# Decoder layer on eight cores: first keys in two contraction steps, second weight piece ahead of most context tiles

### What is the reference?

```python
qkv = x @ qkvw + qkvb                                # 32 heads of 16
x = layernorm(x + softmax(q k^T / 4) v @ ow + ob)    # self attention
q = rmsnorm(x) * ln_w @ wq.T                         # 32 heads
k, v = ctx @ wk.T, ctx @ wv.T                        # 8 heads, each for 4 query heads
x = layernorm(x + softmax(q k^T / 4) v @ wo.T)       # cross attention
g, u = x @ gate.T * gs, x @ up.T * us                # int32 weights, 1792 wide
x = layernorm(x + (silu(g) * u) @ down.T * ds)
```

### What was edited?

Once the first half of x and of the key weights is split, two new steps contract chunks 0 and 1 of keys 0 and 1 into their two PSUM banks; the steps "keys" 0 and 1 then add chunks 2 and 3 only. The number of matmuls stays as it was. The two halves of the query weights become steps of their own, after keys 0 and after keys 1, where they stood together before keys 0. The context weights and the first context splits move from behind keys 1 to behind keys 3. SyncE issues the first half of the query weights ahead of the first two context tiles, and the second ahead of the next two; the broadcast of the value bias moves behind the context weights.

```diff
--- before.py
+++ after.py
@@ -65,13 +65,13 @@
 QST_DMAS = 2 * TERMS + TERMS
 
 
-def triple(nc, out, lhs, rhs):
+def triple(nc, out, lhs, rhs, first=True, end=True):
 
     last = None
     for n, ((ah, al), (bh, bl)) in enumerate(zip(lhs, rhs)):
-        nc.tensor.matmul(out, ah, bh, start=n == 0, stop=False)
+        nc.tensor.matmul(out, ah, bh, start=first and n == 0, stop=False)
         nc.tensor.matmul(out, ah, bl, start=False, stop=False)
-        last = nc.tensor.matmul(out, al, bh, start=False, stop=n == len(lhs) - 1)
+        last = nc.tensor.matmul(out, al, bh, start=False, stop=end and n == len(lhs) - 1)
     return last
 
 
@@ -164,7 +164,7 @@
 
 
 
-    steps = [("inputs", 0), ("weights", 0, 0), ("inputs", 1), ("weights", 0, 1), ("weights", 1)]
+    steps = [("inputs", 0), ("weights", 0, 0), ("half_keys", 0), ("half_keys", 1), ("inputs", 1), ("weights", 0, 1)]
     taken = 0
     reduced = 0
     queried = 0
@@ -230,8 +230,9 @@
             early_queries()
         steps.extend([("weigh", b, n, 2), ("weigh", b, n, 3)])
 
-    steps += [("keys", 0), ("keys", 1), ("ctx_weights",)] + [("split", n) for n in range(SPLIT_AHEAD)]
-    steps += [("keys", 2), ("keys", 3), ("queries", 0), ("weights", 2)] + [("queries", m) for m in range(1, CH)]
+    steps += [("keys", 0), ("weights", 1, 0), ("keys", 1), ("weights", 1, 1), ("keys", 2), ("keys", 3), ("ctx_weights",)]
+    steps += [("split", n) for n in range(SPLIT_AHEAD)]
+    steps += [("queries", 0), ("weights", 2)] + [("queries", m) for m in range(1, CH)]
     steps += [("values", 0), ("scores", 0, 0)] + [("values", b) for b in range(1, BATCH)]
     for b in range(BATCH):
         if b > 0:
@@ -482,18 +483,19 @@
                 load_half(h, pieces[0][:, rows, :])
             sp.dma_start(bqk_b[:, :], bqk).then_inc(qk_const_in, 16)
             sp.dma_start(mask[:, :], head_mask).then_inc(qk_const_in, 16)
+            for h in range(2):
+                load_half(half_of(1, h), pieces[1][:, 2 * h:2 * h + 2, :])
+                for n in range(2 * h, 2 * h + 2):
+                    load_ctx(n)
+            load_half(CTX_HALF, wkvT)
             sp.dma_start(bv_b[:, :], bv.partition_broadcast(SEQ)).then_inc(const_in, 16)
-            for n in range(CH):
-                load_ctx(n)
-            load_weights(1)
-            load_half(CTX_HALF, wkvT)
             sp.dma_start(bout_b[:, :], bout.partition_broadcast(SEQ)).then_inc(const_in, 16)
             sp.dma_start(lnw_b[:, :], lnw.partition_broadcast(SEQ)).then_inc(const_in, 16)
             load_x(0)
             load_x(1)
             units_sent = 0
             for step, *at in schedule:
-                if step == "weights" and at[0] + 1 < len(pieces) and at[0] > 0:
+                if step == "weights" and at[0] + 1 < len(pieces) and at[0] > 0 and at[1:] != [0]:
                     load_weights(at[0] + 1)
                 elif step == "inputs" and at[0] == 1:
                     for n in range(CH, CF):
@@ -547,15 +549,21 @@
                     pe.wait_ge(x_read[i], ring.before(step))
                 return ps_x[:, i, :], x_full[i]
 
-            def some_features(out, m, slot, tokens):
+            def some_features(out, m, slot, tokens, chunks):
 
                 at = slice(m * P, (m + 1) * P)
-                return triple(nc, out, [(w_h[:, slot, c, at], w_l[:, slot, c, at]) for c in range(CH)],
-                              [(xT_h[:, c, tokens], xT_l[:, c, tokens]) for c in range(CH)])
-
-            def features(step, slot, tokens=slice(0, TOK)):
+                return triple(nc, out, [(w_h[:, slot, c, at], w_l[:, slot, c, at]) for c in chunks],
+                              [(xT_h[:, c, tokens], xT_l[:, c, tokens]) for c in chunks], first=0 in chunks, end=CH - 1 in chunks)
+
+            def features(step, slot, tokens=slice(0, TOK), chunks=range(CH)):
                 out, full = use(step)
-                some_features(out[:, tokens], step[1], slot, tokens).then_inc(full, 1)
+                some_features(out[:, tokens], step[1], slot, tokens, chunks).then_inc(full, 1)
+
+            def half_keys(m):
+
+                assert ring.before(("keys", m)) == 0
+                pe.wait_ge(w_split, 1)
+                some_features(ps_x[:, ring.bank(("keys", m)), 0:TOK], m, 0, slice(0, TOK), range(CH // 2))
 
             def hidden(step, left, slot):
 
@@ -653,8 +661,10 @@
                     pe.wait_ge(w_split, half_of(first_use[s], 1) + 1)
                 if step == "inputs":
                     pe.wait_ge(in_split, at[0] + 1)
+                elif step == "half_keys":
+                    half_keys(*at)
                 elif step == "keys":
-                    features(s, 0)
+                    features(s, 0, chunks=range(CH // 2, CH) if ("half_keys", at[0]) in schedule else range(CH))
                 elif step == "queries":
                     features(s, 1)
                 elif step == "values":
```

### What does the profiler show before the change?

The page is one execution under the profiler, slowest core; times in us unless marked ns, Lnnn a source line. Parts: engine busy times, 40 slices in busy tenths (PEclk is TensorE's granted clock), DMA queues, the critical chain, the costliest instruction groups (busy, mean ns, idle before and its releaser), DMA issues. The chain is left out here.

```text
span 602.0 us, 8693 instructions; the slowest of 8 cores (584.1 to 602.0 us)
## 1 busy us (share of the span) xinstructions
PE 522.3 (87%) x3161; PEld 357.3 (59%) x3161; DVE 334.2 (56%) x594; ACT 286.6 (48%) x463; POOL 149.9 (25%) x180
## 2 busy tenths in 40 slices
PE   2779898699898867999999999999999697499991
PEld 2777666577666635555565555555565343488880
DVE  2434355443376673887787777887885002233335
ACT  3310554534343120467776777667776582132220
POOL 1230676876556427010001000100000000000005
PEclk9789999999898997999999999999999797699997
DMA  8680364474752617937275464817211200241201
GB/s 188 146 264 4 100 203 135 142 147 124 138 174 80 107 47 125 124 88 143 56 108 103 85 106 85 138 43 140 66 54 37 31 1 1 88 140 52 54 0 54
DMA packets 35080, 59.01 MB, mean 98 GB/s; under 512 B 9929, under 2 KB 20874, under 8 KB 35034
## 3 DMA queue, kind: packets, MB, share of 16 engines
q1 hardware_dynamic: 29418, 48.18, 36.1%
q10 hardware_dynamic: 5616, 10.23, 7.1%
HBM read 49.10 MB, written 9.19 MB: 97 GB/s over the span
## 5 line engine op out<-in xcount | busy, mean ns | idle before, releaser
L1409 ACT ACTIVATE c_prob<-c_ps_st 120x800 f32<-120x800 f32 (+1 forms) x192 | 156.6, 838 | 86.7 <-PE c_ps_st L1319 79.5
L1439 DVE TENSOR_REDUCE c_pmax<-c_ps_mx 128x1 f32<-128x480 f32 (+1 forms) x252 | 150.6, 650 | 33.2 <-PE c_ps_mx L120 32.7
L1333 PE MATMUL c_ps_pv<-c_prob,vaug 120*17 120x400 f32 (+1 forms) x768 | 83.8, 509 | 0.4 <-ACT c_prob L1409 0.4
L967 POOL TENSOR_TENSOR e_cx_l<-e_cx_f,e_cx_h 128x480 fp32r<-128x480 f32 (+1 forms) x48 | 60.7, 1275 | 45.6 <-ACT e_cx_h L738 44.5
L1319 PE MATMUL c_ps_st<-c_qst,kst 128*120 128x400 f32 (+1 forms) x144 | 41.7, 384 | 5.3 <-DMA c_qst<-c_mrest_l 5.2
L1319 PEld LDWEIGHTS c_ps_st<-c_qst,kst 128*120 128x120 f32 (+1 forms) x144 | 23.6, 189 | 31.6 <-issue 13.9
L1319 PE MATMUL c_ps_st<-qst,kst 128*120 128x400 f32 (+1 forms) x144 | 40.4, 362 | 0.0
L1562 POOL CAST gate_h<-c_stage 128x512 fp32r<-128x512 int32 x12 | 7.4, 613 | 124.4 <-DMA c_stage<-gate 124.4
L120 PE MATMUL c_ps_mx<-kst,c_qst 96*128 96x480 f32 (+3 forms) x108 | 37.5, 399 | 0.1
L1801 DVE SCALAR_TENSOR_TENSOR f_hid<-f_ps_u,f_us,f_act_g 128x400 f32<-128x400 f32 x14 | 8.9, 634 | 48.7 <-PE f_ps_u L1731 48.7
L1319 PEld LDWEIGHTS c_ps_st<-qst,kst 128*120 128x120 f32 (+1 forms) x144 | 24.2, 182 | 18.0 <-issue 15.3
(11 more groups left out here) (223 smaller groups left out, 1091.0 us busy)
## 6 DMA issues: line engine op xcount, KB each, us to landing
e_cx_f<-ctxT SPq DMA_DIRECT2D x32, 240.0 KB, 3.5
kst<-kparts_scratch SPq DMA_DIRECT2D x36, 180.5 KB, 6.1
e_cx_f<-ctxT SPq DMA_DIRECT2D x16, 242.0 KB, 3.2
f_stage<-down SPq DMA_DIRECT2D x14, 256.0 KB, 2.6
c_stage<-gate ACTq DMA_DIRECT2D x13, 256.0 KB, 3.6
c_stage<-up ACTq DMA_DIRECT2D x13, 256.0 KB, 2.7
c_stage<-down ACTq DMA_DIRECT2D x13, 256.0 KB, 2.8
e_stage<-wqkv SPq DMA_DIRECT2D x6, 512.0 KB, 8.7
```

The costliest lines, as they stand in the source:

```text
L967: nc.gpsimd.tensor_tensor(cx_l[:, n % CX, 0:w], cx_f[:, n % CF, 0:w], cx_h[:, n % CX, 0:w].bitcast(F32), ALU.subtract).then_inc(cx_split, 1)
L1333: done = nc.tensor.matmul(ps_pv[32 * c:32 * c + VW, 0:REP * SEQ], vaug[0:KTN[k], b, k, GROUPS * part + c, :], prob[0:KTN[k], s % 2, c, :], ...
L1409: nc.scalar.activation(prob[0:KTN[k], s % 2, 2 * pair:2 * pair + 2, :], ps_st[0:KTN[k], pair, :, 0:REP * SEQ], ACT.Exp).then_inc(exp_done[ ...
L1439: nc.vector.reduce_max(out, scores, AX.X).then_inc(mx_read, 1)
```

### What were the times without the change?

| what | before |
|---|---|
| median of 3 runs | 598.25 us |
| profiled execution: time, span of its slowest core | 603.81 us, 602.0 us |
| spans of the eight cores | 584.1 to 602.0 us |
| TensorE busy, VectorE busy | 87%, 56% of the span |
| TensorE: keys 0 begin, keys 2 begin, queries 3 begin, first context matmul | 13.60, 24.45, 41.65, 58.43 us |
| matmuls of keys, start to start | 0.33 us just after a wait, 0.18 us from about 6 us later |

### Did it help?

About level: a run takes 0.36% less time than it did.

The changed kernel takes 596.01 us, the kernel before 598.04 us (medians of 20 runs each, beside each other); the ratio is 0.9964, 95% interval 0.9948 to 0.9981. Medians are of all executions; ratios and means of spans leave out the executions in which cores ran long at a lower clock, and one trace, that of the change without the half steps, has two such cores (6 and 7). The profiled executions span 594.5 and 602.0 us on their slowest cores, but these 7.5 us are not the change's: the slowest core of the kernel before spent 291.4 us between its first cross attention and its first feed forward matmul, where its other seven cores and all eight after the change spent 282.2 to 285.4 us.

The account below looks back on a forecast made before the run. The prediction took the start of queries 3, held by the value weights' split, to set all that follows, bound by TensorE. Of some 9 us gained at queries 0 it kept 4.5 us, giving 593.8 us, range 588 to 598.5 us.

Parts of the forecast that it names:

- Earlier keys, no keys' wait: First 42 us: TensorE begins at 9.45 us, not 13.60; the 3.5 us keys' wait goes; queries 0 start some 9 us earlier.
- Most of this is lost in front of queries 3: Before queries 3: most of the 9 us is not kept, as queries 3 wait for the value weights' split, 38.54 us before.
- What is left at queries 3: Start of queries 3: 3 to 8 us earlier according to how tightly the load queue is filled, taken as 4.5 us.
- The forecast's 4 us: Issue of the context weights: near 18 us instead of 21.94 us, 4 us earlier; the bias broadcast takes back about 1 us.
- The rest, bound by TensorE, shifts as a whole: Everything behind the start of queries 3: bound by TensorE, moves earlier by the same 4.5 us.
- the way to a slower kernel: Start: value weights land no earlier, TensorE idles longer, lower clock later, 600 us; slower by over 1% given 0.04.

### Why was the prediction right in direction and range, and about twice too large?

The forecast was 593.8 us, 4.5 us less than before, in a range of 588 to 598.5 us; measured were 596.01 us, 0.36% or some 2 us less. The direction and the range came out right, but in part by luck: the forecast had every core gain by an earlier start of the last query product, and the average core gained nothing that could be measured; what fell was the distance of the slowest core from it.

**Earlier keys, no keys' wait: right.** Queries 0 were to start about 9 us earlier. On the mean of the eight cores they start at 22.75 us instead of 30.07 us, 7.3 us earlier. The wait for the keys to be read fell from 3.5 to 1.0 us on the slowest core of the trace.

**Most of this is lost in front of queries 3: right, and the main cause of the small result.** Queries 3, the last query product, need VectorE to have read an earlier query product, which in VectorE's order stands behind the split of the value weights. These weights land hardly earlier than before, so TensorE, done sooner, waits longer: 8.17 us instead of 2.68 us (means of the cores). What holds them is shown by a run: with the value weights issued ahead of the broadcasts, of x and of the fifth context tile, and all else as in the change, queries 3 started at 33.18 us instead of 37.70 us and the kernel took 589.95 us, a ratio to the kernel before of 0.9887 (0.9832 to 0.9941, from 4 executions) where the change has 0.9964.

**What is left at queries 3: mis-sized.** The term was 3 to 8 us, taken as 4.5 us; it measured 1.65 us in one execution and 2.8 us in another (39.35 us before, 37.70 and 36.53 us after). The context weights were to be issued 4 us earlier and were issued 3.0 us earlier (18.55 instead of 21.53 us, means); the value weights, behind one more broadcast and the same small loads, only 1.6 us earlier (24.21 instead of 25.80 us). Of the 3.0 us, the second value half, whose split comes last, kept 2.3 us at its issue and 1.65 us at its landing (34.77 instead of 36.42 us), which is what queries 3 gained. The forecast's 4 us were read from the one core of the trace, the slowest, where the context weights left at 21.94 us.

**"The rest, bound by TensorE, shifts as a whole": the step that failed.** From the first context matmul on it holds only within some 0.5 us a stage, which is as much as the gain left by then. It does not hold between queries 3 and the context. In the kernel before, the four cores that had waited 1.2 to 2.0 us did that stretch at the granted clock 1.00 in 14.4 us, and the four that had waited 3.0 to 4.8 us at 0.84 to 0.89 in 15.9 to 16.8 us. After the change all eight wait 5.1 to 10.0 us and all need 15.8 to 17.1 us, at a granted clock of 0.83 to 0.90, that is, part of the stretch at 1.2 GHz instead of 2.4 GHz. With the wait filled by 44 matmuls without use, the clock was 1.00 and the stretch 14.3 to 14.5 us on the five cores where the filling sufficed; on the other three both stayed as after the change. This shows that the clock is the reason. The mean price is 1.1 us, and the first context matmul keeps 0.6 us (1.6 us in the other execution). The forecast had mentioned a lower clock only as part of the way to a slower kernel, and put no price on it in its sum.

The Trainium skill (TensorE: Matmul & The Clock Gate, "Wait — 56ns, not 53.3ns?") gives N/1.2 ns from start to start at the lower clock and N/2.4 + 2.5 ns at the higher; for 400 columns that is an estimate of 333 and 169 ns. The traces agree at the lower clock, with 0.33 us, and nearly at the higher, with 0.18 us.

**Where the measured 2 us come from then.** Not from the average core: on one chip its span was 590.44 us after the change and 589.99 us before. The metric is the slowest core, which came from 5.15 to 3.31 us above the mean. The traces suggest a reason that no run isolates: before, the cores that got their weights late also fell to the lower clock, so a range of 7.6 us between the cores at queries 3 became 9.4 us at the context; after, all cores fall to it, and 6.2 us become 7.1 us. So a late core, slow in that stretch before and after, keeps its gain, and an early one loses it: the latest core reaches the context at 57.22 instead of 59.69 us, the earliest at 50.10 instead of 50.25 us. The second execution of the change agrees (5.3 us become 6.6 us), and so does an execution of the kernel before with the half steps alone, where again only some cores fell to the lower clock (4.7 us become 7.4 us). That would explain the smaller distance, and it stays an argument.

**The parts of the change.** The half steps alone, on the kernel before, gave a ratio of 0.999 (0.9961 to 1.0019): the keys are read only when the query weights are split, and queries 0 stayed at 30.09 us. The order of loads and weights alone gave 0.999 (0.9966 to 1.0014), with queries 3 at 38.87 us. Neither interval excludes a gain of 0.3%. The mean span of the eight cores tells more: beside the kernel before it was 0.9 us shorter with the half steps alone, which is not clear of the scatter, 2.3 us longer with the new order alone, and 0.45 us longer with both. So the half steps matter together with the new order, where they bring the issue of the context weights 1.1 us forward and save some 1.9 us of the mean core, and the new order without them makes the average core slower. Its trace shows a part of that: queries 3 started 0.5 us earlier than before, but all cores ran the stretch behind them at the lower clock, and the first context matmul came 0.7 us later (means of six cores). The rest is open, as is why the mean core keeps nothing of the 0.6 us that the whole change gains at the first context matmul, beyond the 0.5 us above.

### What carries over to other kernels?

When a chain is shortened, look for the next thing that arrives from outside it, and follow it back through its queue to the loads in front of it: here moving six loads that were not yet needed out of the way brought the ratio from 0.996 to 0.989, a further 0.8% where the whole change had brought 0.4%. A wait costs more than its length if TensorE's clock falls in it (2.8 us more behind a wait of 10 us here), so shortening the work in front of a fixed arrival can give back part of the gain behind it. Where the metric is the slowest of several cores, read events on all of them: the mean core and the slowest can move differently.

### What did the runs show of the hardware that was not expected?

The lower clock behind a wait shows as two groups of otherwise equal cores in the same execution: 14.4 us (granted clock 1.00) and 15.9 to 16.8 us (0.84 to 0.89) for the same instructions in the kernel before. Landings scatter between cores and executions: the second value half landed 6.2 us after its issue on one core of the kernel before and 9.8 us after it on another, and the mean start of queries 3 of one and the same kernel was 37.90 and 39.14 us in two executions. The issue of loads takes time of its own, which goes by more than their size: two loads of x of 200 KB each kept the issuing queue for 4.47 us on the core shown, and for 0.73 to 5.52 us on the eight cores of that execution; four context tiles of 242 KB passed it in two pairs of 0.94 us after the change, and took 5.80 us together on the slowest core before. What holds the queue was not tested. And the first split of the query weights, shown above at 17.62 us, took 1.92 us where the next took 1.21 us; GpSimd was subtracting at that time, as the timeline of the same core shows:

```profile
17.23 1.23 POOL L977 TENSOR_TENSOR e_cx_l<-e_cx_f,e_cx_h 128x484 fp32r<-128x484 f32 x1
```

The Trainium skill (SBUF — State Buffer, "SBUF: two separate sides") says that VectorE and GpSimd share a pair of ports, that an operation of VectorE with two SBUF inputs can be held until one of GpSimd that reads SBUF has ended, and that the two do not share bandwidth. The traces agree, and far beyond this row. In the first 45 us of all eight traces, 346 such subtractions of VectorE (128x1024) with no GpSimd operation beside them took 1.21 to 1.23 us. The 31 that began clearly within a GpSimd operation took 1.26 to 2.21 us, and each ended 1.08 to 1.09 us after that operation did, here at 19.54 us behind 18.46 us. The other way round it is the same: 74 subtractions of GpSimd that began within one of these took 1.77 to 2.26 us instead of 1.19 to 1.26 us, and ended 1.08 to 1.12 us after it.
